# A Mamba block with a gathered FFN on eight cores: norm applications of the scan phase on GpSimd, tail steps in other states, input rows in two buffers

### What is the reference?

```
# x: (8, 2048, 1024); per core one sequence of 2048 rows
h   = layernorm(x)
x_, z = split(h @ W_in)                      # 2048 channels each
u   = silu(causal_conv4(x_) + conv_b)
dt_in, B, C = split(u @ W_x)                 # 1024, 16, 16
dt  = softplus(dt_in @ W_dt + b_dt)
A   = -exp(A_log)                            # 2048 channels x 16 states
# for every channel and each of its 16 states, along the rows:
state = exp(dt * A) * state_before + dt * B * u
y   = (sum over states of state * C + u) * silu(z)
x   = x + layernorm(y @ W_out)               # norm 1
x   = x + layernorm(layernorm(x) @ W[idx] + b[idx])   # norm 2 inside, norm 3 outside
```

### Which lines change?

The `tensor_scalar` that applies a norm moves from VectorE to GpSimd for the first norm of chunks 1 to 3 and for all three norms of the tails of chunks 0 to 2. Those of chunk 0 before the scan phase and of the last chunk's tail stay on VectorE. The statistics stay on VectorE. The tail's steps from the second statistics on get later places (4 to 9 states), while `x2` on GpSimd gets one state earlier and now follows norm 1 directly. The transposes of a norm's result (`ht`, `l2t`) come 2 and 4 states later, and the store of a block 9 states later. The input rows of chunks 1 to 3 for the first norm are loaded in turn into `mb` and `xr` in place of `fb`, with a semaphore for each, so that two loads can be under way.

```diff
         for r in range(4):
-            ln_time[G(0, 2 + r // 2, 4 + 8 * (r % 2))] = (1, r)
+            ln_time[G(0, 2 + r // 2, 8 * (r % 2))] = (1, r)
...
+        def ln_src(c, r):
+            return (fb, mb, xr, fb)[r] if c == 0 else (mb, xr)[r % 2]
+        def ln_norm(c):
+            return v_ln if c == 0 else po_ln
+        def tail_norm(c):
+            return v_tail if c == LASTC else po_tail
...
         def sync_lnx(e, c, r):
-            if r > 0:
-                e.wait_ge(v_ln.sem, v_ln.of("norm", c, r - 1))
-            elif c >= 3:
-                e.wait_ge(st_out[0].sem, st_out[0].of(c - 3, 3))
+            if r >= 2:
+                e.wait_ge(po_ln.sem, po_ln.of("norm", c, r - 2))
...
+            elif r == 0:
+                e.wait_ge(po_tail.sem, po_tail.of("x2", c - 3, 3))
+            else:
+                e.wait_ge(po_tail.sem, po_tail.of("out", c - 3, 3))
             t0 = c * CH + r * 128
-            e.dma_start(out=fb[:, 0:D], in_=dx[t0:t0 + 128, :]).then_inc(ld_lnx.sem, ld_lnx.up(c, r))
+            e.dma_start(out=ln_src(c, r)[:, 0:D], in_=dx[t0:t0 + 128, :]).then_inc(
+                ld_lnx[r % 2].sem, ld_lnx[r % 2].up(c, r))
...
-            if c < LASTC - 1 and (it, s) in ((12, 12), (13, 7), (13, 15), (14, 7)):
-                sync_lnx(e, c + 2, {(12, 12): 0, (13, 7): 1, (13, 15): 2, (14, 7): 3}[(it, s)])
+            if c < LASTC - 1 and (it, s) in ((12, 10), (13, 2), (13, 8), (14, 0)):
+                sync_lnx(e, c + 2, {(12, 10): 0, (13, 2): 1, (13, 8): 2, (14, 0): 3}[(it, s)])
...
-                if it in (3, 6, 9, 12) and s == 4:
+                if it in (3, 6, 9, 12) and s == 13:
                     lt = (it - 3) // 3
                     sync_out(e, c - 1, lt)
...
+        def pool_norm(e, key, dst, src, o):
+            e.wait_ge(ac_ln.sem, ac_ln.of("rstd", *key))
+            return e.tensor_scalar(dst, src, st[:, o + 12:o + 13], st[:, o + 14:o + 15], ALU.subtract, ALU.mult)
+
+        def pool_lnorm(e, c, r):
+            if r > 0:
+                e.wait_ge(pe_g.sem, pe_g.of("ht", c, r - 1, 1))
+            else:
+                e.wait_ge(pe_g.sem, pe_g.of("ht", c - 1, 3, 1))
+                if c > 1:
+                    e.wait_ge(po_cv.sem, po_cv.of("conv", c - 1, 15))
+            pool_norm(e, (c, r), lnb[:, 0:D], ln_src(c, r)[:, 0:D], (r % 2) * 16).then_inc(
+                po_ln.sem, po_ln.up("norm", c, r))
+
+        def pool_norm1(e, c, lt):
+            mx = tail_set(c, lt)[0]
+            pool_norm(e, (c, lt, 1), mx[:, 0:D], mx[:, 0:D], 32).then_inc(po_tail.sem, po_tail.up("norm1", c, lt))
+
+        def pool_norm2(e, c, lt):
+            _, xrx, _, l2x, _, _ = tail_set(c, lt)
...
+            pool_norm(e, (c, lt, 2), l2x[:, 0:D], xrx[:, 0:D], 32).then_inc(po_tail.sem, po_tail.up("norm2", c, lt))
+
+        def pool_norm3(e, c, lt):
+            fx = tail_set(c, lt)[2]
+            pool_norm(e, (c, lt, 3), fx[:, 0:D], fx[:, 0:D], 48).then_inc(po_tail.sem, po_tail.up("norm3", c, lt))
...
         # pool_between
+            if g - 2 in ln_time:
+                pool_lnorm(e, *ln_time[g - 2])
+            if c > 0 and it in (1, 4, 7, 10) and s == 14:
+                pool_norm1(e, c - 1, (it - 1) // 3)
+                pool_x2(e, c - 1, (it - 1) // 3)
+            if c > 0 and it in (2, 5, 8, 11) and s == 7:
+                pool_norm2(e, c - 1, (it - 2) // 3)
...
-                if it in (1, 4, 7, 10) and s == 15:
-                    pool_x2(e, c - 1, (it - 1) // 3)
-                if it in (3, 6, 9, 12) and s == 3:
+                if it in (3, 6, 9, 12) and s == 8:
+                    pool_norm3(e, c - 1, (it - 3) // 3)
                     pool_sum(e, c - 1, (it - 3) // 3)
...
         # pe_between
-                if g - 4 - h in ln_time:
-                    pe_ht(e, *ln_time[g - 4 - h], h)
+                if g - 6 - h in ln_time:
+                    pe_ht(e, *ln_time[g - 6 - h], h)
-            if c > 0 and it in (2, 5, 8, 11) and s in (6, 7):
-                pe_l2t(e, c - 1, (it - 2) // 3, s - 6)
+            if c > 0 and it in (2, 5, 8, 11) and s in (10, 11):
+                pe_l2t(e, c - 1, (it - 2) // 3, s - 10)
-            if c > 0 and it in (2, 5, 8, 11) and s in (10, 13):
-                pe_ffn(e, c - 1, (it - 2) // 3, (s - 10) // 3)
+            if c > 0 and it in (2, 5, 8, 11) and s == 14:
+                pe_ffn(e, c - 1, (it - 2) // 3, 0)
+            if c > 0 and it in (3, 6, 9, 12) and s == 1:
+                pe_ffn(e, c - 1, (it - 3) // 3, 1)
...
         # ac_between: ht, l2t and ffn copies moved alike
-            if c > 0 and it in (2, 5, 8, 11) and s == 3:
+            if c > 0 and it in (2, 5, 8, 11) and s == 5:
                 ac_rstd(e, v_tail, (c - 1, (it - 2) // 3, 2), 32)
-            if c > 0 and it in (3, 6, 9, 12) and s == 1:
+            if c > 0 and it in (3, 6, 9, 12) and s == 6:
                 ac_rstd(e, v_tail, (c - 1, (it - 3) // 3, 3), 48)
...
         # v_between
             if g in ln_time:
                 v_lstats(e, *ln_time[g])
-            if g - 2 in ln_time:
-                v_lnorm(e, *ln_time[g - 2])
-            if c > 0 and it in (1, 4, 7, 10):
-                if s == 12:
-                    v_tail1(e, c - 1, (it - 1) // 3)
-                if s == 14:
-                    v_tail2(e, c - 1, (it - 1) // 3)
-            if c > 0 and it in (2, 5, 8, 11):
-                if s == 2:
-                    v_tail2b(e, c - 1, (it - 2) // 3)
-                if s == 4:
-                    v_tail3(e, c - 1, (it - 2) // 3)
-            if c > 0 and it in (3, 6, 9, 12):
-                if s == 0:
-                    v_tail4(e, c - 1, (it - 3) // 3)
-                if s == 2:
-                    v_tail5(e, c - 1, (it - 3) // 3)
+            if c > 0 and it in (1, 4, 7, 10) and s == 12:
+                v_tail1(e, c - 1, (it - 1) // 3)
+            if c > 0 and it in (2, 5, 8, 11) and s == 4:
+                v_tail2(e, c - 1, (it - 2) // 3)
+            if c > 0 and it in (3, 6, 9, 12) and s == 5:
+                v_tail3(e, c - 1, (it - 3) // 3)
```

More of the change, by code:

```diff
@@ L144, in build_nc @@
         ld_x0 = [sig(f"ld_x0{i}", 16) for i in range(3)]
-        ld_lnx = sig("ld_lnx", 16)
+        ld_lnx = [sig(f"ld_lnx{i}", 16) for i in range(2)]
         ld_win0 = [sig(f"ld_win0{i}", 16) for i in range(8)]
@@ L169, in build_nc @@
         po_tail = sig("po_tail")
+        po_ln = sig("po_ln")
         ac_set = sig("ac_set")
@@ L294, in sync_xr @@
                 e.wait_ge(po_tail.sem, po_tail.of("out", c - 1, 3))
-            else:
-                e.wait_ge(v_ln.sem, v_ln.of("norm", 0, 2))
+            if lt == 0 and c + 2 < NC:
+                e.wait_ge(po_ln.sem, po_ln.of("norm", c + 2, 3))
             t0 = c * CH + lt * 128
@@ L320, in sync_between @@
                     sync_sz_store(e, C, k // 2)
[L321 to L324, removed]
-            if c < LASTC - 1 and (it, s) in ((12, 12), (13, 7), (13, 15), (14, 7)):
-                sync_lnx(e, c + 2, {(12, 12): 0, (13, 7): 1, (13, 15): 2, (14, 7): 3}[(it, s)])
+            if c == 0 and (it, s) in ((1, 1), (1, 5), (2, 4), (2, 12)):
+                sync_lnx(e, 1, {(1, 1): 0, (1, 5): 1, (2, 4): 2, (2, 12): 3}[(it, s)])
+            if c < LASTC - 1 and (it, s) in ((12, 10), (13, 2), (13, 8), (14, 0)):
+                sync_lnx(e, c + 2, {(12, 10): 0, (13, 2): 1, (13, 8): 2, (14, 0): 3}[(it, s)])
             if c > 0:
@@ L444, in pool_x2 @@
             e.wait_ge(ld_xr[p].sem, ld_xr[p].of(c, lt))
-            e.wait_ge(v_tail.sem, v_tail.of("norm1", c, lt))
+            e.wait_ge(tail_norm(c).sem, tail_norm(c).of("norm1", c, lt))
             e.tensor_tensor(xrx[:, 0:D], xrx[:, 0:D], mx[:, 0:D], ALU.add).then_inc(
                 po_tail.sem, po_tail.up("x2", c, lt))
+        def pool_norm2(e, c, lt):
+            _, xrx, _, l2x, _, _ = tail_set(c, lt)
+            if lt > 0:
+                e.wait_ge(pe_g.sem, pe_g.of("l2t", c, lt - 1, 1))
+            elif c > 0:
+                e.wait_ge(pe_g.sem, pe_g.of("l2t", c - 1, 3, 1))
+            else:
+                e.wait_ge(pe_g.sem, pe_g.of("ht", 0, 3, 1))
+            pool_norm(e, (c, lt, 2), l2x[:, 0:D], xrx[:, 0:D], 32).then_inc(po_tail.sem, po_tail.up("norm2", c, lt))
+        def pool_norm3(e, c, lt):
+            fx = tail_set(c, lt)[2]
+            pool_norm(e, (c, lt, 3), fx[:, 0:D], fx[:, 0:D], 48).then_inc(po_tail.sem, po_tail.up("norm3", c, lt))
         def pool_sum(e, c, lt):
             _, xrx, fx, _, _, _ = tail_set(c, lt)
-            e.wait_ge(v_tail.sem, v_tail.of("norm3", c, lt))
+            e.wait_ge(tail_norm(c).sem, tail_norm(c).of("norm3", c, lt))
             e.tensor_tensor(fx[:, 0:D], fx[:, 0:D], xrx[:, 0:D], ALU.add).then_inc(
@@ L686, in pe_ht @@
             ps = pe_open(e, "ht", c, r, h)
-            e.wait_ge(v_ln.sem, v_ln.of("norm", c, r))
+            e.wait_ge(ln_norm(c).sem, ln_norm(c).of("norm", c, r))
             for d in range(4):
@@ L928, in ac_out @@
```

(76 more changed lines are left out.)

8 lines of the change are left out of this document (4 added, 4 removed).

### Where does the old version spend its time?

One profiled execution on the slowest core, in us unless ns is written; L12 is line 12 of the kernel. 1 busy time (PEld: TensorE's weight loads), 2 busy tenths in 40 slices (PEclk: granted clock), 3 DMA queues, 4 the chain that ended last, 5 costly groups with the idle time before them and its releaser, 6 DMA issues.

```text
span 2104.0 us, 34459 instructions; the slowest of 8 cores (2098.7 to 2104.0 us)
## 1 busy us (share of the span) xinstructions
PE 1448.4 (69%) x9057; PEld 744.7 (35%) x9057; DVE 1757.2 (84%) x1679; ACT 1322.9 (63%) x2337; POOL 831.7 (40%) x807
## 2 busy tenths in 40 slices
PE   2577667777857667676867676766877667666665
PEld 1134333333434333333444333333444333333322
DVE  2616898888998889897999797888999999999943
ACT  1338768888667767676667676676767556555512
POOL 1032148887246554564245455555332211111002
PEclk9888779998979888898888887888988777777678
DMA  9025434464523333342512333243321202111021
GB/s 170 12 51 98 91 65 87 84 116 88 111 36 61 76 48 76 56 88 41 112 41 57 54 71 71 49 83 63 67 41 44 48 19 51 28 44 31 11 68 60
DMA packets 103629, 134.97 MB, mean 64 GB/s; under 512 B 41620, under 2 KB 66452, under 8 KB 103444
## 3 DMA queue, kind: packets, MB, share of 16 engines
q0 software_dynamic: 34992, 73.84, 23.4%
q1 hardware_dynamic: 68452, 58.93, 9.5%
HBM read 181.40 MB, written 25.17 MB: 98 GB/s over the span
## 4 chain that ended last, share of the span: by engine, by line
DVE 32%; PE 23%; ACT 18%; issue 17%; POOL 6%; DMA 2%; DVEq 1%; ACTq 1%; POOLq 0%; SPq 0%
DVE hl L1144 20%; ACT da L912 8%; DVE hm L1156 5%; PE psG L580 5%; PE psX L651 5%; PE psG L567 4%; PE psY L667 3%; DVE st L1081 3%; POOL cacc L438 2%; ACT L912 2%; PE psG L634 2%; DVE ygs L1165 2%; DVE cacc L1126 2%; POOL lnb L435 1%; PE psG L620 1%
## 5 line engine op out<-in xcount | busy, mean ns | idle before, releaser
L912 ACT ACTIVATE da<-dtt,pa 128x512 f32<-128x512 f32 x1024 | 725.4, 721 | 524.3 <-DVE hl L1144 521.3
L1144 DVE TENSOR_TENSOR_SCAN hl<-da,hcol,psX 128x512 bf16<-128x512 f32 x768 | 928.0, 1259 | 21.2 <-ACT da L912 11.4
L651 PE MATMUL psX<-diagB,wT 128*128 128x128 bf16 x4096 | 456.5, 243 | 514.1 <-DVE hl L1144 496.5
L651 PEld LDWEIGHTS psX<-diagB,wT 128*128 128x128 bf16 x4096 | 313.9, 107 | 806.1 <-issue 731.5
L667 PE MATMUL psY<-hm,ident_sb 128*128 128x512 bf16 x1024 | 462.1, 452 | 2.8 <-DVE hl L1144 2.8
L1144 DVE TENSOR_TENSOR_SCAN hl<-da,psX 128x512 bf16<-128x512 f32 x256 | 294.7, 1201 | 101.7 <-PE psX L651 60.2
L1156 DVE TENSOR_TENSOR hm<-hl,crep 128x2048 bf16<-128x2048 bf16 x256 | 336.7, 1315 | 0.2 <-DVE hl L1144 0.2
L416 POOL TENSOR_TENSOR dtt<-dtt,sp 128x512 f32<-128x512 f32 x64 | 83.0, 1297 | 421.4 <-ACT sp L901 401.4
L567 PE MATMUL psG<-hT,win 128*128 128x512 bf16 x896 | 244.0, 421 | 5.0 <-ACT zst L836 2.4
L438 POOL TENSOR_TENSOR cacc<-cacc,lnb 128x512 f32<-128x512 f32 x144 | 213.0, 1479 | 21.7 <-POOL lnb L435 0.4
L607 PE MATMUL psG<-dtin,wdt 128*128 128x512 bf16 x512 | 147.0, 439 | 0.5 <-ACT dtin L843 0.5
(11 more groups left out here) (112 smaller groups left out, 1566.5 us busy)
## 6 DMA issues: line engine op xcount, KB each, us to landing
win<-w_in POOLq DMA_DIRECT2D x112, 256.0 KB, 5.7
wxr<-w_x POOLq DMA_DIRECT2D x32, 512.0 KB, 6.6
wdt<-w_dt POOLq DMA_DIRECT2D x64, 256.0 KB, 5.2
d_sz<-zst SPq DMA_DIRECT2D x64, 128.0 KB, 2.7
szl<-d_sz SPq DMA_DIRECT2D x64, 128.0 KB, 2.8
d_yg<-ygs SPq DMA_DIRECT2D x64, 128.0 KB, 1.8
xr<-x SPq DMA_DIRECT2D x15, 512.0 KB, 7.1
fb<-x SPq DMA_DIRECT2D x14, 512.0 KB, 4.9
```

The costliest lines, as they stand in the source:

```text
L651: mm = e.matmul(psX[g % NX][:, q * 128:(q + 1) * 128], wT[:, p * CH + q * 128:p * CH + (q + 1) * 128], diagB[:, s * CH + q * 128:s * CH + ...
L912: e.activation(da[:, b:b + CH], dtt[:, p * CH:(p + 1) * CH], AF.Exp, scale=pa[:, it * 16 + s:it * 16 + s + 1]).then_inc(ac_da.sem, ac_da.u ...
L1144: e.tensor_tensor_scan(hl[:, q * CH:(q + 1) * CH], da[:, b:b + CH], psX[g % NX][:, 0:CH], init, ALU.mult, ALU.add).then_inc(v_ss.sem, v_ss ...
```

### How fast was the old version?

| what | before |
|---|---|
| time, median of 3 (range) | 2108.95 us (2107.02 to 2140.25) |
| the profiled execution's own time | 2105.58 us |
| its span (cores: 2098.7 to 2104.0) | 2104.0 us |
| VectorE (DVE) busy | 1757.2 us, 84% |
| TensorE (PE) busy | 1448.4 us, 69% |
| ScalarE (ACT) busy | 1322.9 us, 63% |
| GpSimd (POOL) busy | 831.7 us, 40% |
| chain that ended last, by engine | DVE 32%, PE 23%, ACT 18%, issue 17% |

### What happened to the run time?

Faster: a run takes 5.0% less time than it did.

| what | before | after |
|---|---|---|
| time | 2107.0 and 2109.0 us | 1999.4 to 2005.4 us (median 2001.6) |
| ratio, 95% interval | | 0.9497 (0.9469 to 0.9525) |
| profiled execution's own time, span | 2105.58, 2104.0 us | 1999.41, 1997.9 us |
| VectorE busy | 1757.2 us, 84% | 1717.9 us, 86% |
| TensorE busy | 1448.4 us, 69% | 1424.0 us, 71% |

The kernel became 5.0% faster, 2001.6 us against a forecast of 2008. In some executions the cores of one die show a lower granted clock (0.75 against 0.85) and the time is some per cent longer; the times and ratios in this document are those of the others.

The account below looks back on a forecast made before the run. The prediction took VectorE to bound the scan phase. From 2109 us it took off 138 us of applications and waits and added 37 us handed back, for 2008 us, with a range of 1975 to 2050 us.

Parts of the forecast that it names:

- three terms off the path of the scan: Between scan steps on VectorE: 48 us of norm applications, 44 us of deviation waits, 46 us of x2 waits; 138 us.
- the part given back: In the scan phase: 27 us for decay buffers, 5 us for GpSimd contention, 5 us for TensorE at transposes; 37 us.
- What bounds the kernel: Scan phase: VectorE bounds it, busy 182 of 200 us from 900 to 1100 us; steps wait 10.9 us in 1340 for decay.
- About 44 us of waits for the deviation: VectorE's waits for ScalarE's standard deviations, 22.5 and 13.6 us at norms 2 and 3, some 8 at the others, go.
- 1 us on each of 24 to 30 tiles, 27 us, for ScalarE's decay buffers: Scan phase: without VectorE's pauses ScalarE has less time to run ahead on three decay buffers, giving back 27 us.
- another 5 us: Transposes in the tails: late norm 2 results may hold TensorE now and then, giving back 5 us.
- 48 applications of about 1.8 us (twice 0.89), 85 us in all: GpSimd: the moved norm applications take about 1.8 us each, 85 us in all, which it has room for.
- the prediction's own counter-case: Tail blocks: GpSimd applications of some 6 us delay convolutions and transposes, steps wait for psX, about 2120 us; slower had chance 0.04.
- Its contention should lengthen VectorE's work by 5 us: VectorE's work beside the norm applications moved to GpSimd: GpSimd's contention lengthens it by 5 us.
- The two load buffers change nothing: Input row loads for the first norm: the two buffers change nothing that VectorE waited for.

### Why was the prediction right, and which steps of it missed?

The prediction took three terms off the path of the scan and gave a part back: 138 us gained, 37 returned, 2008 us in all. The kernel took 2001.6 us, ratio 0.9497 (0.9469 to 0.9525). The direction, the mechanism of the gain and the total held. That the part given back came to 35 us against 37 is luck in part, for the sizes inside it did not hold, and the time of an application on GpSimd was twice what was forecast.

**What bounds the kernel.** The forecast said VectorE, with recurrence steps that hardly wait. That held from chunk 1 on, where the 768 steps waited 19.7 us for decay and input before and 37.8 after; in chunk 0 the 256 steps waited 50 and 55 us, and there was less to gain there. The 1024 steps themselves took 1222.6 us before and 1220.8 after.

**The main cause of the outcome** is that VectorE lost three kinds of interruptions between its scan steps, together 140.3 us, of which 35 came back. The scan phase shrank by 105.2 us, and the terms read from the traces sum to 105.4. Before the change VectorE applied 48 norms (48.5 us), waited 46.1 us for ScalarE's standard deviations in front of them, and waited 45.7 us in eight tail blocks for the residual sum x2, because GpSimd, in order, had a convolution before it. Each was shown apart:

- With x2 alone moved ahead of the convolution in the kernel before, the time fell to a ratio of 0.9784 (0.9760 to 0.9807), about 45 us, and no statistic in the scan phase waited for x2 any more. Over two fifths of the gain needed no move of work to another engine.
- With the 48 applications back on VectorE in the kernel after, two states behind their statistics, the ratio to the kernel before was 0.9842 (0.9823 to 0.9861); with four states between (three for norm 1) it was 0.9667 (0.9644 to 0.9690). So 35 us hung on the distance between a statistic and its use, not on the engine.
- From there to the kernel after it is 36 us, in the main the work of the applications themselves, 40.0 us in that kernel's trace. Their 48.5 us before had some 8 us in them that a later place alone took away, since norm 2 fell from 1.37 to 0.81 us once it no longer ran beside GpSimd's `tensor_tensor`.

**"About 44 us of waits for the deviation"** was right in size (46.1), but not all of it could be kept. When the distance removed 43 us of such waits, 18.4 us returned as waits of the steps for their decay: some of the pause had been ScalarE's lateness, which then shows one step further on. The prediction booked it under the waits for the decay.

**"1 us on each of 24 to 30 tiles, 27 us, for ScalarE's decay buffers"** and **"another 5 us" for TensorE held at the transposes**: the sum, 32, was near the measured 25, but its parts were not. The waits for the decay grew by 8.1 us (10.2 with those for the carried state), those for TensorE's input by 14.7. Late results of norm 2 did hold TensorE at the transposes, in eight of twelve blocks and for 7.6 us in all (us, times, longest us):

```profile
PE psG L758 <- POOL l L458: 7.6, 8, 1.1
```

But in none of the eight did a step of the scan wait in the 9 us that followed, so this is not what lengthened the waits for the input. With applications of 1.1 us on GpSimd at three of the four norms TensorE was never held for one, and the waits for the input were 86.1 us, against 83.2 after the change. What sets them was not isolated further.

**"48 applications of about 1.8 us (twice 0.89), 85 us in all"** is the step that missed by most. They took 3.77 us and up, 183 us in all. The price had been read from a multiplication by a column, and the norm subtracts a column first. On this engine that decides: with the subtraction left out, the same tile took 1.11 us; with the subtraction kept and the second column replaced by a constant, 3.70. The Trainium skill, GPSIMD Engine Reference, section "Engine selection", has one-input elementwise work at roughly the line rate on GpSimd. The multiplication at 1.11 us, against VectorE's 0.81 for a whole norm, is near that, the subtraction at 3.70 is not, and the measurement decides. It cost VectorE nothing that shows, because GpSimd had the room (51% busy after) and the transposes had been put three to four states behind the application; by the prediction's own counter-case 6 us would have been too much.

**"Its contention should lengthen VectorE's work by 5 us"** was 9.2 us, and for another reason. The volume of GpSimd's work is not what counts. The product of four states by C (`hm`) grew by 9.9 us with x2 alone moved and no norm on GpSimd. And of the 30 `hm` that began during a norm on GpSimd in the kernel after, 25 took their 1.20 us. The other five, which began within 0.8 us of the norm's start, took 1.48 to 2.01 us, 2.2 us over in all. What counts is whether another instruction of GpSimd is under way at the moment `hm` begins: behind a `tensor_tensor`, or a `tensor_scalar` that only multiplies, `hm` ended 1.1 us after that instruction's end, as if it had waited for it. The Trainium skill, GPSIMD Engine Reference, section "Key points", says that GpSimd shares its SBUF interfaces with VectorE and contends with VectorE instructions that have two SBUF inputs. `hm` has two, and the trace agrees for GpSimd's `tensor_tensor`, at 1.59 us for each of 12 that met x2; beside the subtracting norm it shows nothing of the kind in 25 of 30. So it is a matter of phase. With the subtraction or the multiplication left out of each norm, most applications took 1.1 us, x2 came 1.8 us earlier, met `hm` in all 12 blocks for 19.1 us in place of 0, and the kernel took 2011.4 and 2014.4 us, against 1999.4 to 2005.4, although GpSimd had 89 us less to do. `hm` took 10.8 us more in all, which is as much as the time lost. No run shifted x2 by itself to show it apart.

Neither the prediction nor the change touched the largest such meeting: two `hm` of 8 us each near the changes of chunk, behind eight `tensor_tensor` (`diagB`, operands of the steps' input) that GpSimd makes in a row. They take 13.7 us over their 1.20 us each in every kernel.

**"The two load buffers change nothing"** held: with one buffer the ratio was 0.9500 (0.9481 to 0.9519). The later places of the tail's steps bring nothing that shows by themselves either: with them, x2 early and the norms on VectorE two states behind, the ratio was 0.9842, against 0.9784 for x2 alone, and `hm` was 9.4 us longer in it. That they are what lets results of 3.8 us arrive in time is argued; no run put the norms on GpSimd at the old places.

### What carries over to other kernels?

On the engine that paces a kernel, look at what it waits for between its main instructions before moving work off it: here one call moved ahead of an eight-microsecond job on a side engine gave 45 us, and two more states between a statistic and its use 35 us. Price an operation on another engine by a row with the same operator, not by one of the same shape. And after a move, check the pacing engine's own instructions for collisions: a side engine that gets faster can land in a worse phase, and a long run of its instructions without a gap can hold a single product of 1.2 us for 7 us.

### What did the runs show of the hardware?

- GpSimd's `tensor_scalar` of 128 x 1024 f32 takes 1.11 us for a multiplication by a column and a constant, 3.70 us with a subtraction first and a constant second, and 3.77 us with a subtraction and two columns. VectorE takes 0.81 us for the last.
- VectorE's product of two bf16 tiles of 128 x 2048 takes 1.20 us alone. If a GpSimd `tensor_tensor` is already under way when it begins, it ends 1.1 us after that one's end: 2.79 us behind an x2 that had 1.7 us to go. The same holds behind a `tensor_scalar` that multiplies by a column (1.58 us behind a tap with 0.5 us to go). Behind eight GpSimd products without a gap it ended 1.1 us after the last and took 8.18 us. Where the two began together, it took its 1.20 us and GpSimd's addition was the longer one, 2.32 us in place of 1.27.
- Beside the subtracting `tensor_scalar` of 3.77 us it takes 1.20 us if it begins 1.2 us or more into it. The five that began in its first 0.8 us all ended about 2.26 us after the norm's start, as if held for the first 1.06 us of 3.77; why only there, no run shows.
- VectorE's scan steps kept their mean, 1.20 us in chunk 0 and 1.26 us after it, in every kernel, whatever GpSimd did beside them.
- VectorE's own norm 2 (128 x 1024, f32 to bf16) took 1.37 us where it began during a GpSimd `tensor_tensor` with 0.82 us to go, ending 0.55 us after it, and 0.81 us where a later place had moved it away.
